# Issuing the three projection weight loads from ScalarE's queue in an eight-core attention kernel

**Profiler page.** How to read it: one execution, slowest core, us unless ns; L and a number is a source line. 1 busy time by engine, 2 the same in 40 slices (tenths; PEclk the granted TensorE clock), 3 DMA queues, 4 the chain that set the end, 5 groups by cost and what they waited for, 6 DMA issues and landing times.

```text
span 49.5 us, 1147 instructions; the slowest of 8 cores (47.8 to 49.5 us)
## 1 busy us (share of the span) xinstructions
PE 42.0 (85%) x266; PEld 31.0 (63%) x266; DVE 31.6 (64%) x130; ACT 24.0 (49%) x67; POOL 14.9 (30%) x40
## 2 busy tenths in 40 slices
PE   0899959609999967999999999999999999959800
PEld 0343436219586726698999999999997953326400
DVE  0600460075584299999999959269978999837520
ACT  1900020394839499005989897999152023274000
POOL 1788400005639003540000700000701697830000
PEclk9999999995559999999999999999999999998555
DMA  0297999998000000000000000000000000000353
GB/s 0 56 202 161 232 294 263 259 301 253 25 0 0 0 7 13 7 0 0 0 0 0 0 0 0 0 13 0 0 0 7 0 0 7 0 0 0 136 207 134
DMA packets 2502, 3.19 MB, mean 64 GB/s; under 512 B 240, under 2 KB 1792, under 8 KB 2496
## 3 DMA queue, kind: packets, MB, share of 16 engines
q1 hardware_dynamic: 2464, 3.10, 22.3%
q0 software_dynamic: 32, 0.02, 0.8%
HBM read 2.53 MB, written 0.59 MB: 63 GB/s over the span
## 4 chain that ended last, share of the span: by engine, by line
PE 53%; DMA 13%; issue 10%; POOL 6%; DVE 4%; SPq 4%; ACT 3%; POOLq 0%; DVEq 0%; ACTq 0%
PE psum L874 13%; DMA w_raw<-w_qkv_dram 13%; PE psum L856 7%; PE psum L815 5%; PE psum L921 5%; PE psum L891 4%; PE psum L946 3%; PE psum L899 3%; PE psum L940 3%; PE psum L909 3%; POOL rstd L319 2%; PE psum L881 2%; PE psum L830 2%; PE psum L804 2%; DVE result L652 1%
## 5 line engine op out<-in xcount | busy, mean ns | idle before, releaser
L946 PE MATMUL psum<-warm 128*128 128x512 bf16 x32 | 10.0, 436 | 1.4 <-DVE warm L489 1.4
L874 PE MATMUL psum<-w_hi,yt 128*128 128x416 f32 x18 | 5.7, 369 | 0.4 <-DVE yt L556 0.4
L231 POOL TENSOR_TENSOR q_norm<-q_exp,q_rsum 128x288 f32<-128x288 f32 x2 | 1.9, 956 | 12.0 <-DVE q_rsum L579 12.0
L946 PEld LDWEIGHTS psum<-warm 128*128 128x128 bf16 x32 | 3.0, 107 | 3.9 <-issue 2.1
L921 PE MATMUL psum<-mix,q_ch 97*128 97x224 f32 (+1 forms) x24 | 5.1, 356 | 0.0
L314 POOL TENSOR_TENSOR rstd<-var,minus_half 128x1 f32<-128x1 f32 x6 | 3.2, 543 | 5.5 <-DVE var L537 5.4
L815 PE MATMUL psum<-x_tok,seg_pt 128*128 128x193 f32 x12 | 3.4, 418 | 1.5 <-ACT seg_pt L348 1.5
L921 PEld LDWEIGHTS psum<-mix,q_ch 97*128 97x128 f32 (+1 forms) x24 | 4.3, 189 | 0.3 <-issue 0.3
L874 PE MATMUL psum<-w_lo,yt 128*128 128x416 f32 x12 | 4.2, 352 | 0.0
L874 PEld LDWEIGHTS psum<-w_hi,yt 128*128 128x128 f32 x18 | 3.4, 187 | 1.2 <-issue 1.2
L815 PEld LDWEIGHTS psum<-x_tok,seg_pt 128*128 128x128 f32 x12 | 2.6, 237 | 2.2 <-issue 2.0
(11 more groups left out here) (101 smaller groups left out, 98.2 us busy)
## 6 DMA issues: line engine op xcount, KB each, us to landing
w_raw<-w_qkv_dram SPq DMA_DIRECT2D x2, 304.0 KB, 5.9
x_tok<-x_tok_dram SPq DMA_DIRECT2D x2, 288.0 KB, 5.9
rest_raw<-w_rest_dram SPq DMA_DIRECT2D x1, 304.0 KB, 6.3
x_ch<-x_ch_dram SPq DMA_DIRECT2D x1, 288.0 KB, 4.9
out<-result SPq DMA_DIRECT2D x1, 288.0 KB, 2.3
x_ch<-x_ch_dram SPq DMA_DIRECT2D x1, 192.0 KB, 2.6
out<-result SPq DMA_DIRECT2D x1, 192.0 KB, 1.9
wp_ext<-wp_t_dram SPq DMA_DIRECT2D x1, 168.0 KB, 6.3
```

Source lines behind the costliest of these rows:

```text
L231: return vec.tensor_tensor(by_head(q_norm[b][:, :, half_heads]), by_head(q_exp[b][:, :, half_heads]), q_rsum[b][:, :, g * GH:(g + 1) * GH] ...
L874: last = nc.tensor.matmul(qv_ps(b, t), yt[b][:, c, t * P:(t + 1) * P], w[:, a, 0:QVR], start=(i == 0), stop=(i == len(passes) - 1))
L946: nc.tensor.matmul(bank(free_bank)[:, 0:wide * P].rearrange("p (r c) -> p r c", c=P), still, still.unsqueeze(1).to_broadcast([P, wide, P]) ...
```

**Old kernel.**

- time, median of 3 runs (range): 50.71 us (50.69 to 51.3)
- the profiled execution: own time, span of its slowest core: 51.03 us, 49.5 us
- spans of the 8 cores: 47.8 to 49.5 us
- mean granted clock, cores 0 to 7: 0.969, 0.994, 0.924, 0.990, 0.987, 0.966, 0.988, 0.964
- busy: TensorE, VectorE, ScalarE, GpSimd: 42.0, 31.6, 24.0, 14.9 us
- chain of waits, shares of the span: TensorE 53%, DMA 13%, issue 10%, GpSimd 6%, VectorE 4%, ScalarE 3%
- moved by DMA: 2502 packets, 3.19 MB

**Reference program.**

```python
def reference(x, Wq, bq, Wk, bk, Wv, bv, Wp, bp, weights_in, weights_out):   # x: 16 x 750 x 192
    # 1. every second token of each segment of 128 attends within its segment
    xs = pad(x).reshape(B, -1, 128, D)[:, :, ::2, :]
    h = softmax(xs @ xs^T / sqrt(D)) @ xs
    # 2. linear attention, 12 heads of 16, on the layer-normed h
    y = layernorm(h)
    q, k, v = softmax(y @ Wq.T + bq, -1), softmax(y @ Wk.T + bk, tokens), y @ Wv.T + bv
    h = h + (q @ (k^T @ v) / 4) @ Wp.T + bp
    # 3. a tree of 11 levels: each token takes a path of nodes by the signs of its logits
    logits = layernorm(h) @ weights_in.T
    return h + (gelu(logits) on the path taken) @ weights_out
```

**Change tried.** The three loads of w_raw and rest_raw leave SyncE's list and are issued by ScalarE, right after it preloads the table of the exponential, in the same order.

```diff
@@ block.sync
             sp.dma_start(x_ch[0][:, 1:NT, :, :], x_ch_in[0, :, 1:NT]).then_inc(x_ch_loaded[0], 16)
             sp.dma_start(x_ch[1][:, :, :, :], x_ch_in[1]).then_inc(x_ch_loaded[1], 16)
             sp.dma_start(x_tok[0][:, :, 0:D], x_tok_in[0]).then_inc(x_tok_loaded[0], 16)
-            sp.dma_start(w_raw[:, 0, :], w_qkv_in[:, 0, :]).then_inc(w_a_loaded, 16)
-            sp.dma_start(rest_raw[:, :], w_rest_in).then_inc(rest_loaded, 16)
-            sp.dma_start(w_raw[:, 1, :], w_qkv_in[:, 1, :]).then_inc(w_b_loaded, 16)
             sp.dma_start(x_tok[1][:, :, 0:D], x_tok_in[1]).then_inc(x_tok_loaded[1], 16)
             sp.dma_start(wp_nat[:, :, :], wp_nat_in).then_inc(wp_nat_loaded, 16)
             sp.dma_start(wp_ext[:, :, 0:D], wp_t_in).then_inc(wp_t_loaded, 16)
@@ block.scalar
             nc.scalar.preload_act_table(ACT.Exp)
+            act.dma_start(w_raw[:, 0, :], w_qkv_in[:, 0, :]).then_inc(w_a_loaded, 16)
+            act.dma_start(rest_raw[:, :], w_rest_in).then_inc(rest_loaded, 16)
+            act.dma_start(w_raw[:, 1, :], w_qkv_in[:, 1, :]).then_inc(w_b_loaded, 16)
             exponentials(0)
             round_weights(0)
             blocks(0)
```

**Forecast.** The prediction took a load, the first half of w_raw, to bound the kernel; with x_tok[0] later under packet sharing, products start 0.1 to 0.5 us later, giving 50.9 us, a little above the old time; range 49.8 to 52.0 us.

**After the run.** Change in run time: +2.4%.

The kernel became slower: 51.98 us, median of 5 executions (51.55 to 53.14), against 51.3 us (50.69 to 52.27) before in the same session. The ratio is 1.0244 with a 95% interval of 1.0188 to 1.0299, which is 1.2 us; whether the loss is above 2% the interval leaves open.

The account below looks back on a forecast made before the run.

Parts of the forecast that it names:

- the three loads, placed behind the table load that ends at 2.35 us, start 0.8 us earlier: Weight loads on ScalarE: wait out the table load, start 0.8 us earlier, no longer behind x_ch and x_tok.
- A second queue adds no bandwidth, it only shares it: DMA engines, already at 160 to 300 GB/s from 3.7 us: what the weights gain, x_tok[0] loses.
- the two queues alternate by packet, so x_tok[0] lands at 11.1 to 11.5 us: Input loads: x_tok[0] ends after nearly all weights; segment products start 0.1 to 0.5 us later; held the likelier case.
- sharing by bytes: Input loads, the less likely case: x_tok[0] lands at about 10 us and 0.7 to 1 us is won.
- the products start when x_tok[0] lands: Segment products on TensorE: the landing of x_tok[0] sets their start, 0.1 to 0.5 us later than 11.03 us.
- a shift of the products passes whole to the end: Segment products to kernel end: unstated assumption that their start, 0.1 to 0.5 us later, moves the total time equally.
- way to the slower side, products at half speed on more cores: Segment products: late x_ch[1] and x_tok[0] idle TensorE, its clock stays at half speed, costing a further microsecond: 51.9 us.

**Why the prediction missed.**

The kernel took 2.4% longer; the prediction said 50.9 us, 0.4% longer, and gave more than 2% slower a chance of 0.30. The measured 51.98 us lies just inside its range of 49.8 to 52.0 us, but the change is about six times as large as the one forecast.

**The main cause.** The weight loads did not wait for ScalarE's table load. They were issued at 1.09 us, while the table load ran from 1.06 to 2.34 us, and so shared the DMA engines with the second load of x_ch[0], issued at 1.52 us. That load landed at 6.85 us in place of 4.25 us (medians of the cores), the first exponential came at 9.20 us in place of 7.18 us, and the segment products at 12.93 us in place of 11.09 us. With the same three loads held back on ScalarE until 2.47 us and nothing else changed, the ratio to the kernel before fell from 1.0244 to 0.9956 (interval 0.9903 to 1.001). And with all loads back on SyncE and only that x_ch[0] load put one place later, behind x_ch[1], so that it landed at 6.75 us, the median core took 49.55 to 50.15 us in three executions, against 48.4 to 48.7 us before and 49.25 to 50.1 us in the changed kernel.

**The step that failed: the three loads, placed behind the table load that ends at 2.35 us, start 0.8 us earlier.** They started 2.0 us earlier. The prediction read the place in the list as a place in time, and so put the cost for x_ch[0] at nothing. The kernel before issues no load from ScalarE, so its trace could not show whether such an issue goes past a running table load. The Trainium skill, "ScalarE: Activation LUTs", section "What ACT_TABLE_LOAD costs", gives about 1283 ns for the table load; the trace agrees with 1.28 us, and it shows that this time does not delay a DMA issue that follows.

**"A second queue adds no bandwidth, it only shares it" held.** The input was complete in the same slice, and from 2.5 to 9 us core 4 moved 1.56 MB in place of 1.44 MB. The Trainium skill, "DMA: Bandwidth & Descriptors", section "Issuing engines are not separate DMA queues", says that DMAs from several engines interleave on the same 16 DMA engines and save only issue time; by that rule, the trace agrees.

**The term that was mis-sized: the two queues alternate by packet, so x_tok[0] lands at 11.1 to 11.5 us.** It landed at 11.80 us, close to that, but by luck, as the weights had started 1.3 us earlier than assumed. With the weights held back on ScalarE until 2.47 us, about the assumed timing, it landed at 10.30 us, near the "about 10 us" of sharing by bytes that the prediction held the less likely, and the products started at 10.61 us, earlier than before and not later. From 7 to 9.5 us of that run, over all cores, SyncE's queue moved 3,750 packets with 2.80 MB and ScalarE's 1,538 with 3.32 MB, so not packet for packet. In the changed kernel the packets were even on core 4 from 2.5 to 9 us (423 to 404), but mostly against the larger packets of x_ch. The Trainium skill, "DMA: Bandwidth & Descriptors", section "Queues, rings and completion order", has each DMA engine take turns between its queues by whole packets of typically 9 to 17 descriptors; the counts of the profile, even in the one run and over two to one in the other, don't settle whether it does so here.

**That the products start when x_tok[0] lands failed.** In the changed kernel they started 0.8 to 1.8 us after it had landed, on every core with no wait before them. The prediction followed only the two loads that it had named, half 0 of w_raw and x_tok[0], and took TensorE's fillers to end at 9.48 us as before. With x_ch[0] late, everything on TensorE behind the scores that read its second load was late too. When two pairs of fillers were left out of the changed kernel, the products came 0.74 us earlier at the same landings. The late x_tok[0] is the next limit. In the kernel before, with only x_tok[0] put behind the weights on SyncE (landing at 11.55 us), the median core took no longer in one execution, but 0.65 to 0.8 us longer in the four others.

**The silent step: that a shift of the products passes whole to the end.** They came 1.84 us later, the projections of q and v only 0.96 us later (19.26 against 18.30 us), and the median core took 0.9 us longer. From the products to the projections there are 6.33 us in the changed kernel, so before, products at 11.09 us would have allowed 17.42 us; the other 0.88 us was a wait for wp_nat, which lands at 13.55 us. This slack swallowed half of the loss, and it also caps the gain: before, TensorE already waited for wp_nat on five of eight cores, and with the issue held to 2.47 us on all eight. There the projections came 0.39 us earlier, with a wp_nat that landed 0.3 us earlier. Products 0.7 to 1 us earlier, the prediction's gain under sharing by bytes, would therefore not have brought that much at the end.

**The clock.** The prediction's way to the slower side, products at half speed on more cores, did not occur: in the profiled executions the six products took about 2 us on one core before (2.04 us, granted clock 0.57 from 11 to 13 us) and on one core after (2.14 us on core 3, the slowest, where the granted clock reads 1.00), and 1.15 to 1.22 us on all others. It did occur with the weight loads held on ScalarE until x_ch[0] had landed: half 0 of w_raw came at over 12 us on two cores, TensorE idled, the granted clock fell to 0.5 there, and the ratio was 1.0598.

**What stays open.** The median core explains 0.9 to 1.0 us of the 1.2 us that the ratio stands for; the rest is a difference between the slowest core and the median one, for which no run shows a cause. How the loss divides between x_ch[0] and x_tok[0] has no interval: the run with only x_ch[0] late has three usable executions and no usable trace of TensorE, and each of the two loads late alone costs something, so the two don't add. Also, TensorE's stretch from the scores of that x_ch[0] load to the last filler before the products took 6.06 us in place of 5.28 us (medians), as its matmuls ran slower on more cores (four fillers took 1.89 us on all eight cores, before on three); the granted clock reads 1.00 in both, and no record shows why.

**What to carry to other kernels.**

Moving loads to a second queue reorders them against all that is in flight; write down for each load already queued when its reader needs it, and let the moved ones start behind those, by a semaphore that fires at the right time and not by their place in an engine's list. Here 1.4 us of delay turned a loss of 2.4% into none, and 3.4 us of delay made a loss of 6%. Before pricing a gain, follow the path behind the wait that goes away: the next load, here wp_nat at 13.5 us, may catch most of it.

**What the hardware showed that was not expected.**

A DMA issue on ScalarE's queue goes out while the table load ahead of it in the same list runs (1.09 us against 1.06 to 2.34 us). One 304 KB load on the second queue delays a 192 KB load issued 0.4 us after it on the other by 1.75 us (6.00 against 4.25 us); all three together delay it by 2.6 us. Two queues that both have work need not share packet for packet: with the weights issued at 2.47 us, 3,750 packets with 2.80 MB went beside 1,538 with 3.32 MB from 7 to 9.5 us.
